# Expert rows of a two-layer mixture network summed by TensorE with diagonal gate blocks

## The chip, the cores and the metric

The kernel runs on one core of one Trainium2 chip. The metric is device time in microseconds (us) of one execution, the median over runs. The engines are TensorE (PE in the profile; its weight loads are PEld), VectorE (DVE), ScalarE (ACT), GpSimd (POOL) and SyncE (SP), with 16 DMA engines.

## The reference

The input is 4 x 256 rows of 256 numbers, handled as eight tiles of 128 rows. Each of two layers first mixes its input by a recurrence over a side input and then runs a feed-forward part; residuals are added. The first layer's part is attention and a mixture of eight experts, two of which serve each row. The second layer's part is a gated product in simulated 8-bit numbers. What the change touches is the seam: the sum over a row's two experts, the residual that goes with it, and the second layer's sigmoid of that sum.

```
        for e in range(E):
            we = jnp.sum(gates * (top_idx == e), axis=-1)
            ye = jax.nn.silu(ht @ w1[e]) * (ht @ w3[e]) @ w2[e]
            out = out + we[:, None] * ye
        return out.reshape(Bx, Sx, Dx) + residual
...
            base = jax.nn.sigmoid(r.astype(jnp.float32)) * (num / jnp.maximum(den, 1e-08))
            out = base * (0.8 + 0.2 * tf)
...
        g = _qlinear(qx, sx, sc, w_gate, up_reorder_index, out_idx=down_reorder_index)
        u = _qlinear(qx, sx, sc, w_up, up_reorder_index, out_idx=down_reorder_index)
        t = jax.nn.silu(g) * u
        qt, st, sct = _reorder_quantize_x(t, down_reorder_index)
        y = _qlinear(qt, st, sct, w_down, down_reorder_index)
...
    x = x + _L0_ffn_ref(_L0_cond_ref(x, fside_BxSxS_0, fside_BxSxS_0, L0_cond_w, L0_cond_u, cond_512), L0_ffn_ln_w, L0_ffn_ff_ln_w, L0_ffn_wq, L0_ffn_wk, L0_ffn_wv, L0_ffn_wo, L0_ffn_gate_w, L0_ffn_w1, L0_ffn_w3, L0_ffn_w2)
    x = x + _L1_ffn_ref(_L1_cond_ref(x, fside_BxSxS_0, fside_BxSxS_0, L1_cond_w, L1_cond_u, cond_512), L1_ffn_w_gate, L1_ffn_w_up, L1_ffn_w_down, L1_ffn_up_reorder_index, L1_ffn_down_reorder_index)
```

Here `r` in the second layer's `sigmoid(r)` is the sum in question.

## The kernel before

The program has one hand-ordered instruction list for each engine; semaphores tie the lists together, and an engine works its list strictly in order. The first layer's recurrence, attention and routing come first. Then a stage of 23 expert blocks (`MT`) writes its result rows to DRAM (`ys_dram`, L1052). In that stage VectorE and ScalarE also prepare the second layer's weights: the last two steps are the folds of the gate weights (`x_in`) and the up weights (`w_up`), `fold_low` on VectorE (L1591).

At about 538 us the second layer begins. GpSimd (L1901) issues 16 indirect DMAs, two for each tile, one for each of a row's two experts. They bring the rows into `y12` (in `areg`). The tiles go in five groups, `GROUPS = ((0, 1), (1, 1), (2, 2), (4, 2), (6, 2))` (first tile, count), with a semaphore `gather_in` for each. For each group the following steps run:

- VectorE `combine` (L1616 to 1623): two fused multiply-adds of 128x256 per tile add gate times expert row into `x1`, which is the buffer `x0` that already holds the residual; the gates are columns 3 and 4 of `gts` (in `rt`). It signals `x1_ready`.
- ScalarE `input_gate` (L1061): the sigmoid of `x1`, read from SBUF.
- VectorE `mix_input` (L1644, 1628 to 1632): times the ratio of the recurrence, row peak and scales. ScalarE `scaled_input` (L1079, 1080) and VectorE `round_input` (L1636, 1637) round to 8-bit values.
- TensorE `quantised_transposes` (L679), ScalarE `copy_qxT` (L1069).
- For each tile TensorE `gate_products` into PSUM `sc2` and `up_products` into `pb2` (both L687, 8 products of 128x352); ScalarE `gate_of_tile`, the Silu (L1090); VectorE `inner_rows` (L1661 and the scale of rows); ScalarE `scaled_inner` (L1097, 1098), VectorE `round_inner` (L1636, 1637), TensorE `inner_transposes` (L726) and `down_quantised` (L736), ScalarE `copy_qtT` (L1121). VectorE `output_rows` (L1686), GpSimd's addition of `x1` (L1907) and a DMA end a tile.

`keep_clock` (L402) issues idle products of zeros of 128x512 on TensorE. `link` is an engine's wait on its own instruction before. ScalarE needs a table load when it goes from Silu to sigmoid and back. Of the PSUM banks, the two halves of `pt2` matter: `pt2[:, 0]` takes the transposes of the inner rows, `pt2[:, 1]` idle products.

Of the kernel before, what the change touches and what calls it, by code (L numbers as in the profile page):

```python
# [13 lines left out]
P = 128  # L14
B, S, D = 4, 256, 256
TT = S // P
NT = B * TT
# [49 lines left out]
def build(nc, t, out):  # L67
    ctx = ExitStack()
    with ctx:
# [6 lines left out]
        def cut(region, offset, count, dt=F32):  # L76
            v = region[:, offset:offset + count]
            return v if dt == F32 else v.bitcast(dt)
# [48 lines left out]
        def recurrence_buffers(base):  # L127
# [20 lines left out]
        y12 = cut(areg, 0, 2 * NT * D).rearrange("p (k i n) -> p k i n", k=2, i=NT)  # L148
        qx = cut(areg, 4224, 2 * D, F16).rearrange("p (k i n) -> p k i n", k=2, i=2)
        qxT = cut(areg, 8576, D, F16).rearrange("p (k c n) -> p k c n", k=2, c=C)  # L150
        qts = [cut(areg, at, INTER // 2, F16) for at in (4864, 14464)]
        qtT = [cut(areg, at, NI * P // 2, F16).rearrange("p (c n) -> p c n", c=NI) for at in (5216, 6240)]
        yo = cut(areg, 5728, 2 * D).rearrange("p (k n) -> p k n", k=2)
# [102 lines left out]
            "w_ready xT_done xT_copied upa_done upb_done silu_a_done silu_b_done inner_a_done inner_b_done "  # L256
            "inner_high inner_low tmi_ready w2hi_done w2lo_done down_done y_copied "

            "x1_ready sgx_ready qx_ready qxT_done qxT_copied gatep_done upp_done gate_ready inner_ready "
            "inv_ready scaled_ready fold_ready fold_high fold_low xinv_ready xout_ready xscaled_ready qt_ready qtT_done qtT_copied dn_done yo_read yo_ready").split()  # L260
        s = {n: sem(n) for n in names}
        s_f = [sem(f"f_in{b}") for b in range(B)]
# [127 lines left out]
        def _(pe):  # L390
# [11 lines left out]
            def keep_clock(bank, count):  # L402

                for _ in range(count):
                    nc.tensor.matmul(bank.rearrange("p (a n) -> p a n", a=4), zeros[:, :],
                                     zeros.rearrange("p (a n) -> p a n", a=1).to_broadcast([P, 4, P]), start=True, stop=True)
# [264 lines left out]
            def quantised_transposes(i):  # L671
                group = [g for g, (first, count) in enumerate(GROUPS) if first <= i < first + count][0]
                pe.wait_ge(s["qx_ready"], group + 1)
                if i >= 1:
                    pe.wait_ge(s["qxT_copied"], i)
                else:
                    pe.wait_ge(s["xT_copied"], MT)
                for c in range(C):
                    last = nc.tensor.transpose(po[:, :].bitcast(F16)[:, c * P:(c + 1) * P], qx[:, i // 2 % 2, i % 2, c * P:(c + 1) * P], identb[:, :])  # L679
                last.then_inc(s["qxT_done"], 1)  # L680
# [59 lines left out]
            pe.wait_ge(s["fold_high"], 2)  # L740
            pe.wait_ge(s["fold_low"], 2)
            pe.wait_ge(s["inner_low"], 2 * MT)
            pe.wait_ge(s["x1_ready"], 1)
            keep_clock(pt2[:, 1, :], 10)
            quantised_transposes(0)
            gate_products(0)
            quantised_transposes(1)
            up_products(0)
            gate_products(1)
            up_products(1)  # L750
            keep_clock(pt2[:, 1, :], 10)
            inner_transposes(0)
            keep_clock(pt2[:, 1, :], 16)
            quantised_transposes(2)
            gate_products(2)
            up_products(2)
            quantised_transposes(3)
            for i in range(3, NT):
                gate_products(i)
                up_products(i)  # L760
                if i + 1 < NT:
                    quantised_transposes(i + 1)
                inner_transposes(i - 2)
                down_quantised(i - 3)
                keep_clock(pt2[:, 1, :], 2)
# [13 lines left out]
        def _(act):  # L779
# [278 lines left out]

            def input_gate(g):

                act.wait_ge(s["x1_ready"], g + 1)  # L1061
                first, count = GROUPS[g]
                nc.scalar.activation(xsig[:, first:first + count, :], x1[:, first:first + count, :], ACT.Sigmoid).then_inc(s["sgx_ready"], 1)

            def copy_qxT(i):
                act.wait_ge(s["qxT_done"], i + 1)
# [97 lines left out]
        def _(dve):  # L1164
# [3 lines left out]
            def link(ins):  # L1168

                links[0] += 1  # L1170
                ins.then_inc(s["dve_link"], 1)
                dve.wait_ge(s["dve_link"], links[0])
# [416 lines left out]
            def fold_low(m):  # L1589
                dve.wait_ge(s["fold_high"], m + 1)  # L1590
                V.scalar_tensor_tensor(w_fold[m][:, 1], fold[m], WS, w_fold[m][:, 0], ALU.mult, ALU.subtract).then_inc(s["fold_low"], 1)  # L1591

            for n in range(MT):
# [9 lines left out]
                    beside_b[n]()  # L1603
                if n == MT - 2:
                    w2_low(MT - 1, (MT - 1) % 2)
            for m in range(2):
                fold_low(m)


            dve.wait_ge(s["xsum_ready"], 1)  # L1610
            dve.wait_ge(s["ratio1_copied"], B)
            dve.wait_ge(s["scale_in"], 32)

            def combine(g):

                first, count = GROUPS[g]  # L1616
                dve.wait_ge(s_g[g], 32 * count)
                for k in range(2):
                    for i in range(first, first + count):
                        last = V.scalar_tensor_tensor(x1[:, i, :], y12[:, k, i, :], gts[:, i, 3 + k:4 + k], x1[:, i, :], ALU.mult, ALU.add)  # L1620
                    if k == 0:
                        link(last)
                last.then_inc(s["x1_ready"], 1)

            def scale_of_rows(at, value, i, n, done, step):

# [59 lines left out]
                V.scalar_tensor_tensor(yo[:, k, :], pw[:, 0:D] if i < NT - 1 else sc2[:, 1, 0:D], rs[:, 7, i:i + 1], srow[:, 2 * INTER:], ALU.mult, ALU.mult)\  # L1686
                    .then_inc(s["yo_read"], 1)

            combine(0)
            mix_input(0)  # L1690
            combine(1)
            round_input(0)
            mix_input(1)
            round_input(1)
            combine(2)
            inner_rows(0)
            inner_rows(1)
            round_inner(0)
            mix_input(2)
            combine(3)  # L1700
            combine(4)
            round_input(2)
            round_inner(1)
            mix_input(3)
# [229 lines left out]
```

## Time and profile before

| what | value |
|---|---|
| median of 3 runs (lowest, highest) | 628.87 us (628.11, 630.49) |
| the profiled execution's own time | 628.96 us |
| its span in the trace | 627.0 us, 10881 instructions |
| busy: PE, PEld, DVE, ACT, POOL | 498.5, 408.3, 500.4, 361.2, 239.3 us |
| second layer, from the last expert row's DMA (L1052) to the end | 538.47 to 627.0 us |
| in 535 to 627 us: combines (L1620), sigmoids (L1063), gathers (L1901) | 16 of 484 ns, 5 of 545 ns, 16 of 1024 ns |

The rows of the trace below are of one execution, and its times are microseconds from the span's start; 1.96 us of the execution's own time lie outside the span. A timeline row gives start, duration, engine, line, operation, result and operands, count, and in brackets how long the engine had been idle and what ended that. "issue" there means that the engine waited for nothing that the profile shows, "remote" a semaphore whose sender the profile does not name. `x` in the rows is the buffer `x0`, `sc`, `pb`, `pt` and `po` are the PSUM banks.

### The profile page before, as it was taken

What the parts mean: (1) busy time and instruction counts of PE and PEld (TensorE: products, weight loads), DVE (VectorE), ACT (ScalarE), POOL (GpSimd) and SP (SyncE); (2) the same over time, 40 slices, a digit from 0 to 9 for tenths busy, and PEclk for the clock granted to TensorE, in tenths of its full rate; (3) what the DMA queues carried; (4) which work ended last, traced back from release to release, by engine and by line L of the source; (5) the groups of instructions that cost most, each with busy time, mean ns of one, the idle gap of its engine ahead of it and who ended that gap; (6) DMA issues with size and microseconds to landing.
All of it is one profiled execution on the core that took longest, in us unless ns stands there. A gap on an engine that the chain in (4) does not pass through costs nothing.

```text
span 627.0 us, 10881 instructions
## 1 busy us (share of the span) xinstructions
PE 498.5 (79%) x3859; PEld 408.3 (65%) x3859; DVE 500.4 (80%) x978; ACT 361.2 (58%) x765; POOL 239.3 (38%) x204
## 2 busy tenths in 40 slices
PE   2011298699999999999649999999999999356884
PEld 1000133368888888887528999999999999223553
DVE  4999877688888888977456978989999899448893
ACT  3336235777777878785217447574565455437762
POOL 3244014844444435540545087542324510360011
PEclk9999999999999999999769999999999999778896
DMA  8300004050000000000249899899869751130001
GB/s 257 142 1 1 0 1 134 1 176 2 1 2 2 1 2 10 27 1 3 66 167 374 283 312 236 276 272 294 277 256 324 283 132 49 53 99 0 9 25 36
DMA packets 36530, 71.87 MB, mean 115 GB/s; under 512 B 5275, under 2 KB 21915, under 8 KB 36219
## 3 DMA queue, kind: packets, MB, share of 16 engines
q10 hardware_dynamic: 15280, 40.77, 19.5%
q1 hardware_dynamic: 18123, 22.26, 10.5%
q0 software_dynamic: 3072, 8.14, 5.1%
q8 instruction: 31, 0.51, 0.4%
q14 instruction: 24, 0.20, 0.1%
HBM read 66.03 MB, written 5.12 MB: 113 GB/s over the span
## 4 chain that ended last, share of the span: by engine, by line
PE 56%; DVE 24%; issue 7%; ACT 6%; DMA 3%; POOL 1%; another core or an unknown queue 1%; SPq 1%; ACTq 0%; DVEq 0%; POOLq 0%; PEldq 0%
PE pw L438 9%; PE pb L438 9%; PE pt L632 6%; PE pb L632 6%; PE sc L479 6%; PE sc L632 6%; PE po L438 4%; PE pt L490 3%; DVE areg L1227 2%; DVE areg L1213 2%; DVE areg L1211 2%; DVE areg L1572 1%; DMA wreg<-in_L_ffn_w 1%; DVE breg L1284 1%
## 5 line engine op out<-in xcount | busy, mean ns | idle before, releaser
L1785 POOL TENSOR_TENSOR breg<-breg,con 128x512 f32<-128x512 f32 x32 | 40.7, 1272 | 81.4 <-ACT breg L883 81.4
L438 PE MATMUL pb<-areg,wreg 128*128 128x512 f16 x240 | 58.3, 379 | 2.0 <-ACT breg L883 1.9
L891 ACT ACTIVATE breg<-breg,mx 128x128 f32<-128x128 f32 (+1 forms) x128 | 56.6, 445 | 2.0 <-DVE mx L1335 2.0
L438 PE MATMUL pw<-areg 128*128 128x256 f16 x406 | 56.5, 273 | 1.3 <-DVE areg L1579 1.3
L1004 ACT CAST areg<-areg 128x512 f16<-128x512 f32 (+1 forms) x46 | 25.8, 564 | 50.8 <-DVE areg L1565 48.8
L479 PE MATMUL sc<-areg,breg 128*128 128x128 f32 (+1 forms) x256 | 48.9, 335 | 6.7 <-DVE mx L1335 5.4
L632 PE MATMUL pb<-areg,wreg 128*128 128x128 f32 x448 | 52.7, 275 | 0.6 <-issue 0.6
L632 PEld LDWEIGHTS pb<-areg,wreg 128*128 128x128 f32 x448 | 51.3, 192 | 0.9 <-issue 0.8
L632 PE MATMUL pt<-areg,wreg 128*128 128x128 f32 x424 | 49.9, 275 | 1.4 <-DMA wreg<-in_L_ffn_w 1.4
L632 PEld LDWEIGHTS pt<-areg,wreg 128*128 128x128 f32 x424 | 48.5, 192 | 1.6 <-DMA wreg<-in_L_ffn_w 1.6
L632 PE MATMUL sc<-areg,wreg 128*128 128x128 f32 x416 | 49.2, 275 | 0.1
L479 PEld LDWEIGHTS sc<-areg,breg 128*128 128x128 f32 x256 | 39.0, 195 | 14.3 <-issue 4.6
L632 PEld LDWEIGHTS sc<-areg,wreg 128*128 128x128 f32 x416 | 47.8, 192 | 0.3 <-issue 0.2
L1827 POOL DMA_INDIRECT areg<-h_dram,row_ids x23 | 28.8, 1251 | 48.1 <-PE po L619 36.4
L1780 POOL TENSOR_TENSOR breg<-breg 128x512 f32<-128x512 f32 x32 | 44.4, 1389 | 4.4
L900 ACT CAST breg<-pt 128x768 f16<-128x768 f32 x32 | 25.5, 797 | 34.4 <-PE pt L490 34.4
L438 PEld LDWEIGHTS pw<-areg 128*128 128x128 f16 x406 | 39.5, 98 | 6.0 <-DVE areg L1579 1.6
L996 ACT ACTIVATE areg<-wreg 128x1792 f16 x23 | 39.2, 1704 | 3.7 <-issue 3.4
L1335 DVE CUSTOM_DVE_ANT_0 breg<-sc,con 128x128 f32<-128x128 f32 (+1 forms) x128 | 38.0, 353 | 2.4 <-PE pt L490 1.5
L438 PEld LDWEIGHTS pb<-areg,wreg 128*128 128x128 f16 x240 | 22.3, 98 | 26.2 <-ACT breg L883 3.4
L415 PE MATMUL sc<-con,areg 128*128 128x128 f32 x16 | 4.5, 435 | 42.3 <-DVE areg L1230 42.3
L1284 DVE TENSOR_TENSOR breg<-pb,con 128x512 f32<-128x512 f32 x40 | 27.5, 687 | 13.1 <-PE pb L438 10.6
(258 smaller groups left out, 1283.6 us busy)
## 6 DMA issues: line engine op xcount, KB each, us to landing
wreg<-in_L_ffn_w ACTq DMA_DIRECT2D x40, 896.0 KB
wreg<-in_L_ffn_w SPq DMA_DIRECT2D x14, 896.0 KB
ys_dram<-areg ACTq DMA_DIRECT2D x23, 128.0 KB
wreg<-in_L_ffn_wq SPq DMA_DIRECT2D x1, 2048.0 KB, 9.2
wreg<-in_L_ffn_wo SPq DMA_DIRECT2D x1, 2048.0 KB, 8.2
areg<-in_fside_BxSxS ACTq DMA_DIRECT2D x4, 256.0 KB, 5.5
x_in<-in_x SPq DMA_DIRECT2D x4, 256.0 KB, 4.6
h_dram<-areg SPq DMA_DIRECT2D x8, 128.0 KB
```

Of the source, the lines that this page charges most:

```text
L438: last = nc.tensor.matmul(bank, w(a), m(b), start=first and k == 0, stop=final and k == 2)
L479: last = nc.tensor.matmul(sc2[:, b, o:o + w], qr[:, buf, b * S + qb * P:b * S + (qb + 1) * P], kT[:, kv, pair * PAIR + b * S:pair * PAIR + ...
L632: last = nc.tensor.matmul(bank[:, j * P:(j + 1) * P], up_w[n % SLOTS_UP][:, m, c, at:at + P], xsT[:, parity, c * P:(c + 1) * P], start=c = ...
L891: last = nc.scalar.activation(pr[:, parity, b, o:o + w], pr[:, parity, b, o:o + w], ACT.Exp, bias=mx[:, parity, k:k + 1], scale=-1.0, accu ...
L900: nc.scalar.copy(pT[:, parity, 0], pt2[:, :, 0:BLK]).then_inc(s["pThi_done"], 1)
L996: nc.scalar.activation(w2s[parity][0].rearrange("p c n -> p (c n)"), wreg[:, bass.ds((e % RING) * WDOWN, WDOWN)], ACT.Copy, scale=WS).then ...
L1004: nc.scalar.copy(hhT[parity][:, 0, lo // P:hi // P, :], inner[:, lo:hi].rearrange("p (c n) -> p c n", n=P))\
L1284: V.tensor_tensor(t1[:, parity, :].rearrange("p (b n) -> p b n", b=2), bank[:, :].rearrange("p (b n) -> p b n", b=2), rope_cos.rearrange(" ...
L1335: last = V.tensor_tensor_reduce(out=pr[:, parity, b, o:o + w], in0=sc2[:, b, o:o + w], in1=mask[:, o:o + w], scale=-SCALE, scalar=3e38, op ...
L1780: G.tensor_tensor(dst, t1[:, parity, :], t2[:, parity, :], ALU.add).then_inc(s["radd_done"], 1)
L1785: G.tensor_tensor(t2[:, parity, :].rearrange("p (b n) -> p b n", b=2), t2[:, parity, :].rearrange("p (b n) -> p b n", b=2), rope_sin.rearr ...
L1827: G.indirect_dma_start(out=xs[n % 4], out_offset=None, in_=h2_dram[:, :], in_offset=bass.IndirectOffsetOnAxis(ap=row_ids[:, n:n + 1], axis ...
```

## The change

The combines leave VectorE. For each tile TensorE now forms the same sum as three fp32 products of 128x256 in one half of `pt2`: a diagonal block of the first gate times the first expert's rows, a diagonal block of the second gate times the second expert's rows, and the identity times `x0`. ScalarE takes the sigmoid straight from that PSUM bank and then copies the sum into `x1`, for GpSimd's addition at the end. `x1_summed` tells ScalarE that a group's sum is done; `x1_ready`, now sent by ScalarE's copy, tells TensorE that the bank is free for the next group. VectorE builds the 16 diagonal blocks with two products of 128x1024 between the two folds, in weight memory that the experts no longer use. The idle products move to `sc2` and `pw`; there are 24 ahead of the first sum.

```diff
+        diag = cut(wreg, RING * WDOWN + 2 * WUP, 2 * NT * P).rearrange("p (k i n) -> p k i n", k=2, i=NT)
...
             pe.wait_ge(s["inner_low"], 2 * MT)
-            pe.wait_ge(s["x1_ready"], 1)
-            keep_clock(pt2[:, 1, :], 10)
+            pe.wait_ge(s["inner_b_done"], MT)
+            pe.wait_ge(s["y_copied"], MT)
+            pe.wait_ge(s["diag_ready"], 1)
+            pe.wait_ge(s["xsum_ready"], 1)
+
+            def sum_rows(g):
+
+                first, count = GROUPS[g]
+                pe.wait_ge(s_g[g], 32 * count)
+                if g >= 1:
+                    pe.wait_ge(s["x1_ready"], g)
+                for j in range(count):
+                    i, bank = first + j, pt2[:, 1, j * D:(j + 1) * D]
+                    nc.tensor.matmul(bank, diag[:, 0, i, :], y12[:, 0, i, :], start=True, stop=False)
+                    nc.tensor.matmul(bank, diag[:, 1, i, :], y12[:, 1, i, :], start=False, stop=False)
+                    last = nc.tensor.matmul(bank, ident, x0[:, i, :], start=False, stop=True)
+                last.then_inc(s["x1_summed"], 1)
+
+            keep_clock(sc2[:, 0, :], 24)
+            sum_rows(0)
+            keep_clock(sc2[:, 0, :], 4)
+            sum_rows(1)
+            keep_clock(sc2[:, 0, :], 6)
             quantised_transposes(0)
             gate_products(0)
             quantised_transposes(1)
             up_products(0)
             gate_products(1)
             up_products(1)
-            keep_clock(pt2[:, 1, :], 10)
+            sum_rows(2)
+            keep_clock(pw[:, :], 4)
             inner_transposes(0)
-            keep_clock(pt2[:, 1, :], 16)
+            sum_rows(3)
+            keep_clock(pw[:, :], 4)
+            sum_rows(4)
+            keep_clock(pw[:, :], 4)
             quantised_transposes(2)
             gate_products(2)
             up_products(2)
             quantised_transposes(3)
+            pe.wait_ge(s["x1_ready"], len(GROUPS))
...
             def input_gate(g):
 
-                act.wait_ge(s["x1_ready"], g + 1)
+                act.wait_ge(s["x1_summed"], g + 1)
                 first, count = GROUPS[g]
-                nc.scalar.activation(xsig[:, first:first + count, :], x1[:, first:first + count, :], ACT.Sigmoid).then_inc(s["sgx_ready"], 1)
+                rows = pt2[:, 1, 0:count * D].rearrange("p (i n) -> p i n", n=D)
+                nc.scalar.activation(xsig[:, first:first + count, :], rows, ACT.Sigmoid).then_inc(s["sgx_ready"], 1)
+                nc.scalar.copy(x1[:, first:first + count, :], rows).then_inc(s["x1_ready"], 1)
...
-            for m in range(2):
-                fold_low(m)
...
+            fold_low(0)
+            dve.wait_ge(s["upb_done"], MT - 2)
+            for k in range(2):
+                last = V.tensor_tensor(diag[:, k], ident.rearrange("p (a n) -> p a n", a=1).to_broadcast([P, NT, P]),
+                                       gts[:, :, 3 + k:4 + k].to_broadcast([P, NT, P]), ALU.mult)
+            last.then_inc(s["diag_ready"], 1)
+            fold_low(1)
...
-            def combine(g):
...
-                        last = V.scalar_tensor_tensor(x1[:, i, :], y12[:, k, i, :], gts[:, i, 3 + k:4 + k], x1[:, i, :], ALU.mult, ALU.add)
...
-            combine(0)
             mix_input(0)
-            combine(1)
             round_input(0)
             mix_input(1)
             round_input(1)
-            combine(2)
             inner_rows(0)
             inner_rows(1)
             round_inner(0)
             mix_input(2)
-            combine(3)
-            combine(4)
```

TensorE's list behind the up products of tile 1, before:

```order
L687 MATMUL pb2<-w_up,areg 128x352 [waits inner_ready]
L687 MATMUL pb2<-w_up,areg 128x352 x7
L405 MATMUL pt2<-zeros 128x512 x10
L726 MATMUL pt2<-identb,areg 88x128 [waits inner_low,qt_ready]
L726 MATMUL pt2<-identb,areg 88x128 x7
L405 MATMUL pt2<-zeros 128x512 x16
L679 MATMUL po<-identb,areg 128x128 [waits qxT_copied,qx_ready]
```

And the same place after (L757 and L758 are the products with the gate blocks, L759 the one with the identity; of each group the first tile is shown):

```order
L688 MATMUL pb2<-w_up,areg 128x352 x7
L757 MATMUL pt2<-areg,wreg 128x256 [waits x1_ready,gather_in2]
L758 MATMUL pt2<-areg,wreg 128x256
...
L406 MATMUL pw<-zeros 128x512 x4
L727 MATMUL pt2<-identb,areg 88x128 [waits inner_low,qt_ready]
L727 MATMUL pt2<-identb,areg 88x128 x7
L757 MATMUL pt2<-areg,wreg 128x256 [waits x1_ready,gather_in3]
...
L406 MATMUL pw<-zeros 128x512 x4
L757 MATMUL pt2<-areg,wreg 128x256 [waits x1_ready,gather_in4]
...
L406 MATMUL pw<-zeros 128x512 x4
L680 MATMUL po<-identb,areg 128x128 [waits qxT_copied,qx_ready]
```

The sums of groups 2, 3 and 4 stand where idle products stood, each behind a wait for ScalarE's copy of the group before.

ScalarE's list from the table load ahead of the sigmoid of group 2 to the copy of the transposes of tile 2, before:

```order
L1063 ACT_TABLE_LOAD
L1063 ACTIVATE breg<-x0 128x512 [waits x1_ready]
L1097 ACTIVATE areg<-areg,rs 128x704 [waits inv_ready]
...
L1121 COPY areg<-pt2 88x1024 [waits qtT_done]
L1079 ACTIVATE breg<-breg,rs 128x256 [waits qx_ready,xinv_ready]
...
L1063 ACTIVATE breg<-x0 128x512 [waits x1_ready] x2
L1138 ACT_TABLE_LOAD
L1138 ACTIVATE tf<-con 128x1
L1069 COPY areg<-po 128x256 [waits upp_done,qxT_done]
```

And after:

```order
L1091 ACT_TABLE_LOAD
L1091 ACTIVATE breg<-pt2 128x512 [waits x1_summed]
L1092 COPY x0<-pt2 128x512
L1126 ACTIVATE areg<-areg,rs 128x704 [waits inv_ready]
...
L1150 COPY areg<-pt2 88x1024 [waits qtT_done]
L1108 ACTIVATE breg<-breg,rs 128x256 [waits qx_ready,xinv_ready]
...
L1091 ACTIVATE breg<-pt2 128x512 [waits x1_summed]
L1092 COPY x0<-pt2 128x512
L1091 ACTIVATE breg<-pt2 128x512 [waits x1_summed]
L1092 COPY x0<-pt2 128x512
L1167 ACT_TABLE_LOAD
L1167 ACTIVATE tf<-con 128x1
```

Each sigmoid has a copy of the same bank behind it, and the two last sigmoids are apart.

## Rows read from the trace of the kernel before

**Rows 1.** The page's head: the span.
```profile
span 627.0 us, 10881 instructions
```

**Rows 2.** Chain of waits, 530 to 630 us: start, us, what.
```profile
555.57 7.19 another core or an unknown queue
```

**Rows 3.** Timeline, 536 to 560 us: the last fold and the start of tile 0.
```profile
540.25 1.63 DVE L1591 SCALAR_TENSOR_TENSOR w_up<-breg,w_up 128x1408 f16<-128x1408 f32 x1 [1.54 <-ACT w_up L1013]
...
546.01 1.00 DVE L1620 SCALAR_TENSOR_TENSOR x<-areg,rt,x 128x256 f32<-128x256 f32 x2 [4.14 <-DMA areg<-ys_dram,sloti]
...
547.16 4.02 PE L405 MATMUL pt<-zeros 128*128 128x512 f16 x10 [9.15 <-DVE x L1620]
...
551.02 0.28 PE L679 MATMUL po<-identb,areg 128*128 128x128 f16 x2
...
551.33 0.37 ACT L1069 COPY areg<-po 128x256 f16<-128x256 f16 x1 [1.04 <-PE po L679]
```

**Rows 4.** Timeline, 551 to 565 us: first products of tiles 0 and 1, and their readers.
```profile
551.76 1.37 PE L687 MATMUL sc<-x_in,areg 128*128 128x352 f16 x8 [0.46 <-ACT areg L1069]
...
554.04 1.36 PE L687 MATMUL pb<-w_up,areg 128*128 128x352 f16 x8
...
555.67 0.85 ACT L1090 ACTIVATE areg<-sc,rs 128x704 f32<-128x704 f32 x1 [1.49 <-remote]
...
557.55 2.53 PE L687 MATMUL sc<-x_in,areg 128*128 128x352 f16 x8 [2.15 <-issue]
...
563.20 0.95 DVE L1661 SCALAR_TENSOR_TENSOR areg<-pb,rs,areg 128x704 f32<-128x704 f32 x1 [7.63 <-remote]
...
564.24 0.85 ACT L1090 ACTIVATE areg<-sc,rs 128x704 f32<-128x704 f32 x1 [6.75 <-remote]
```

**Rows 5.** Timeline, 564 to 583 us: from up products of tile 1 to L1661 of tile 2.
```profile
564.21 2.53 PE L687 MATMUL pb<-w_up,areg 128*128 128x352 f16 x8 [4.13 <-DVE areg L1661]
...
568.51 0.63 ACT L1063 ACTIVATE breg<-x 128x512 f32<-128x512 f32 x1
...
569.20 0.88 ACT L1097 ACTIVATE areg<-areg,rs 128x704 f32<-128x704 f32 x1
...
571.69 1.01 ACT L1121 COPY areg<-pt 88x1024 f16<-88x1024 f16 x1 [0.84 <-PE pt L726]
...
574.55 0.63 ACT L1063 ACTIVATE breg<-x 128x512 f32<-128x512 f32 x1
...
576.90 1.28 ACT L1138 ACT_TABLE_LOAD   x1
...
578.31 0.35 ACT L1069 COPY areg<-po 128x256 f16<-128x256 f16 x1
...
578.72 2.53 PE L687 MATMUL sc<-x_in,areg 128*128 128x352 f16 x8 [0.82 <-ACT areg L1069]
...
582.66 0.95 DVE L1661 SCALAR_TENSOR_TENSOR areg<-pb,rs,areg 128x704 f32<-128x704 f32 x1 [1.52 <-ACT areg L1090]
```

**Rows 6.** Costliest groups by line, 535 to 627 us: the combines.
```profile
L1620 DVE SCALAR_TENSOR_TENSOR x<-areg,rt,x 128x256 f32<-128x256 f32 x16 | 7.2, 484 | 4.3 <-DMA areg<-ys_dram,sloti 4.1
```

**Rows 7.** Groups by line and shape, whole span: prices of near kin.
```profile
L479 PE MATMUL sc<-areg,breg 128*128 128x256 f32 x128 | 39.1, 388 | 0.0
...
L1224 DVE TENSOR_TENSOR areg<-areg 128x1024 f32<-128x1024 f32 x4 | 6.0, 1500 | 0.1
...
L1026 ACT ACTIVATE areg<-pb 128x512 f32<-128x512 f32 x8 | 4.8, 597 | 8.4 <-PE pb L632 8.3
```

**Rows 8.** Windows: us, busy time (instructions) of each engine, TensorE's clock, DMA, GB/s.
```profile
core 0: us, PE busy (x) PEld busy (x) DVE busy (x) ACT busy (x) POOL busy (x), PEclk, DMA share, GB/s
...
560.00:565.00 5.00, 0.87 (x4) 0.43 (x4) 1.77 (x2) 0.76 (x1) 1.54 (x2) 0.50 0.28 80
565.00:570.00 5.00, 4.44 (x16) 1.80 (x14) 3.56 (x12) 4.46 (x7) 0.00 (x0) 0.73 0.00 0
```

**Rows 9.** Timeline, 369.5 to 377 us, in the expert stage.
```profile
371.74 0.27 PE L438 MATMUL pw<-areg 128*128 128x256 f16 x1
...
375.44 0.45 ACT L966 COPY areg<-pw 128x352 f16<-128x352 f16 x1 [3.62 <-remote]
```

More of the change, by code:

```diff
@@ L257, in build @@
             "inner_high inner_low tmi_ready w2hi_done w2lo_done down_done y_copied "
-            "x1_ready sgx_ready qx_ready qxT_done qxT_copied gatep_done upp_done gate_ready inner_ready "
+            "x1_ready x1_summed diag_ready sgx_ready qx_ready qxT_done qxT_copied gatep_done upp_done gate_ready inner_ready "
             "inv_ready scaled_ready fold_ready fold_high fold_low xinv_ready xout_ready xscaled_ready qt_ready qtT_done qtT_copied dn_done yo_read yo_ready").split()
@@ L1605, in _ @@
                     w2_low(MT - 1, (MT - 1) % 2)
-            for m in range(2):
-                fold_low(m)
-            dve.wait_ge(s["xsum_ready"], 1)
+            fold_low(0)
[5 more added lines that the diff above has]
+            fold_low(1)
             dve.wait_ge(s["ratio1_copied"], B)
             dve.wait_ge(s["scale_in"], 32)
-            def combine(g):
[L1616 to L1619, printed above, removed]
-                        last = V.scalar_tensor_tensor(x1[:, i, :], y12[:, k, i, :], gts[:, i, 3 + k:4 + k], x1[:, i, :], ALU.mult, ALU.add)
-                    if k == 0:
-                        link(last)
-                last.then_inc(s["x1_ready"], 1)
             def scale_of_rows(at, value, i, n, done, step):
```

## The prediction, made before the changed kernel ran

> **What bounds the kernel now.** I first read the span: 627.0 us [rows 1], 1.96 us less than the 628.96 us of the same profiled execution, whose time is 0.09 us above the median of 628.87. The edit begins where the first layer ends, at about 538 us, so I then read the chain of waits from 530 us. One piece of it is odd: for 7.19 us the chain stands at "another core or an unknown queue" [rows 2]. The timeline shows what that is. TensorE runs the first products of the second layer promptly: gate products of tile 0 from 551.76 to 553.13, up products of tile 0 from 554.04 to 555.40, gate products of tile 1 from 557.55 to 560.08. But those who wait for their ends start much later: ScalarE's Silu at 555.67, VectorE's product L1661 at 563.20, ScalarE's second Silu at 564.24 [rows 4]. I call these **late ends**: 2.5, 7.8 and 4.2 us between the recorded end of a product and its reader's start. Up products of tile 1 (L687, 564.21) come behind L1661.
>
> The late ends lie inside the stretch in which GpSimd issues its 16 gathers; GpSimd is busy for 1.54 us between 560 and 565 us and not at all between 565 and 570, where the DMA share is 0.00 and nothing is late any more [rows 8]. The one other place like it that I found is in the expert stage, also beside gathers: a product that ended at 372.01 released a copy on ScalarE only at 375.44 [rows 9]. What causes them the trace does not show.
>
> From 563 us on, two hand-overs decide: what ScalarE does ahead of its copy L1069 of 578.31, and then the gate products of tile 2 at 578.72, Silu, and L1661 of tile 2 at 582.66 [rows 5]. Behind it VectorE and ScalarE hand each tile to and fro, and the edit takes nothing out of that. So I price the edit by what it does to 582.66 and carry the difference to the end one for one.
>
> **The change, part by part.**
>
> *Removed from VectorE: the combines.* 16 instructions, 7.2 us in all [rows 6]. Four of them (2 at 546.01 [rows 3] and 2 more for tile 1) stand ahead of sigmoids in the start phase; the other 12 are done while VectorE has 7.63 us of waiting ahead of 563.20 [rows 4], or beside ScalarE. On the path they are worth only what the sums that replace them do not cost.
>
> *Added to VectorE: the gate blocks.* Two fp32 products of 128x1024 between the two folds. The nearest row, of this shape with fp32 operands and result, gives 1.50 us [rows 7], and I take it; what the broadcast operands change no row shows, and a third less or more moves the end of the folds by 1 us. The fold L1591 of 540.25 had stood idle for 1.54 us, so the first folds end at 538.71 [rows 3]; with 3.0 us in between, the second ends at 543.3 instead of 541.88.
>
> *Added ahead of TensorE's first transposes.* Queued on TensorE behind its new waits are 24 idle products in place of 10, then all of the second layer. The other new waits (`inner_b_done`, `y_copied`, `xsum_ready`) stand on work that is over before the folds are, so the fold at 543.3 is the last. Ten idle products took 4.02 us [rows 3], 0.40 each, and behind them the clock was back at its high level: the gate products took 1.37 us there [rows 4] and 2.53 where it was low [rows 5]. So I take nine at 0.40 and fifteen at half of that: 6.6 us, until 549.9. Sums of tile 0 are three fp32 products of 128x256 at 0.39 each [rows 7], 1.2 us: 551.1, against combines that ended at 547.0. The sigmoid is **4.1 us late** there, and so are the transposes of 551.02, at 555.1. This delay is covered by the late ends if they last as long as before: L1661 of tile 0 could not start ahead of 563.20 anyway, and with the delay its gate and up products end at about 558 and 560. Were that cover gone, it would cost its 4.1 us against a start that nothing else holds up; that is the first rival's case.
>
> *The combined rows of tiles 2 to 7 move from VectorE, where they lay beside other work, into a chain between two engines.* There is one PSUM bank for the sums. So ScalarE's sigmoid and copy of a group must end before TensorE may sum the next, and ScalarE's list goes on in order. Step by step, with the first L1661 at 563.20 as before:
> - Up products of tile 1 end at 566.75 [rows 5]. Sums of tiles 2 and 3 are six products, 2.3 us at the high clock and 4.7 at the low one. The clock is granted 0.50 from 560 to 565 and 0.73 from 565 to 570 [rows 8], so I take 3.0: 569.7. The sigmoid started at 568.51 before [rows 5], so +1.2.
> - Sigmoid 0.63 [rows 5], copy 0.60 by the row of a PSUM read of this shape [rows 7]: ScalarE's scaling L1097 starts at 571.0 instead of 569.20. From there to the next sigmoid at 574.55 took 5.35 us, of which 0.84 was waiting ahead of the copy of 571.69 [rows 5]; that wait now ends in time, so 4.5: the sigmoid of tiles 4 and 5 is at 575.5, since its sums (started at about 571.3, behind the transposes) are ready. With its copy, 576.7.
> - Only now may TensorE sum tiles 6 and 7: 2.3 and 0.2 of hand-over, 579.2. Sigmoid and copy: 580.4. Table load 1.28 [rows 5], with its small activation 1.5 in all: 581.9, and the copy L1069 ends at 582.3 where it was 578.66. That is **+3.6**.
> - A gain comes with it. Gate products of tile 2 took 2.53 us at the low clock [rows 5]; 1.37 is the price at the high one [rows 4]. With sums and four idle products just ahead of it, as the ten were ahead of tile 0, I take the high clock: gate 582.3 to 583.7, up to 585.0, L1661 of tile 2 at 585.1 instead of 582.66, **+2.4**.
>
> Sum: 628.96 + 2.4 = **631.4**. Bounds: if the sums of both groups run at the low clock, +1.7 and +2.4, of which some is hidden, so up to 635; if the late ends stop a little sooner, up to 3 us is given back, so down to 628.5.
>
> Edits with one answer: the sigmoid from PSUM costs what it did (0.63 against 0.60 for a PSUM read of that shape); two small copies of the start phase lie inside the late ends; the wait for all five groups ahead of gate products of tile 3 has been met by 580.4; gathers, table loads and outputs are the same in number.
>
> **Rivals.**
>
> *The late ends do not come back.* They hit fp16 products that read SBUF beside the gathers; the trace has no case of the same products some 4 us later, and none on fp32 sums. Against it: the gathers are where they were, and the expert stage shows the same beside gathers. Without them: transposes of tile 0 at 555.1, its gate products to 557.2, its up products 3.0 us behind the transposes as before, to 559.5, L1661 at 560, 3 us sooner; a gate block of tile 1 and its up products, 1.4 us each, to 562.5. Sums of tiles 2 and 3 to 564.8, sigmoid and copy to 566.0, ScalarE's list of 4.5 to 570.5, sigmoid and copy 571.7, sums 574.2, sigmoid and copy 575.4, table load 576.9, copy L1069 577.3, gate products 578.7, up products 580.1: L1661 of tile 2 between there and 581.1 instead of 582.66, so **627**, with 624 to 630.5 as its own range (the chain of the one bank still eats most of it). The page "SBUF — State Buffer" of the Trainium skill, section "Who interferes with whom", states that a DMA never contends with a compute engine; by that rule the gathers need not be what makes the ends late, and this rival would stand higher. The rows of 375.44 and 563.20 show late ends only beside gathers, and I follow them.
>
> *Slower: the sums themselves end late.* Place: sums of tiles 0 and 1 run between 550 and 554, inside the gathers. If the end of the sums of tile 1 reaches ScalarE only when the gathers are over, at 563.5, the 4.0 us from the end of the combines to the transposes [rows 3] put those of tile 1 at 567.5, and TensorE's list holds the up products of tile 0 behind them: 569.3 for L1661 of tile 0, +6.1. From there as in the forecast: **637.5**, from 634 to 640. It decides against the forecast from the point at which that end is later than some 557 us. For it: the late ends fall in just this stretch. Against it: the transposes of tile 0 at 551.02 had their reader 0.03 us after their end [rows 3], inside the gathers too.
>
> **How the numbers follow.** Forecast 0.42, no late ends 0.32, late sums 0.14; 0.12 is for what the walk misses, mostly that VectorE's shorter list lets later tiles start sooner than I carry. A measurement of this kernel tells about 0.5% from no change: below 625.7 or above 632.0. Forecast: 0.24 within, 0.18 slower. First rival: 0.12 faster, 0.20 within. Second: 0.14 slower. The rest: 0.08 faster, 0.04 slower. That is 0.20 faster, 0.44 within, 0.36 slower. The range of 624.5 to 637.5 leaves out the upper third of the second rival and most of the rest, under 0.2. The forecast's own range is 628.5 to 635.
>
> **What would show it.** In the changed kernel's timeline: the second fold ends at about 543; first sums at about 550; L1661 of tile 0 at 563 (late ends back) or 560 (gone) or 569 (late sums); the gap between the sigmoid of tiles 4 and 5 and the last sums filled by the copy; the last sigmoid at about 579; L1661 of tile 2 at 585, 580.5 or 591. The prediction is wrong if the sums of tiles 4 to 7 are ready ahead of ScalarE in spite of the one bank, or if the tiles behind tile 2 do not follow L1661 of tile 2 one for one.

## The result, and the profile after

The changed kernel takes 635.06 us in the median of 10 runs (633.24 to 635.81); the kernel before, run beside it, 628.49 us (625.25 to 630.73). The ratio is 1.0102, with a 95% interval of 1.0076 to 1.0128: slower by 1%. The profiled execution took 635.74 us. Its page:

```profile
span 633.9 us, 10993 instructions
...
PE 510.7 (81%) x3917; PEld 418.0 (66%) x3917; DVE 495.9 (78%) x964; ACT 363.0 (57%) x770; POOL 240.9 (38%) x204
```

VectorE is 4.5 us less busy (500.4 before) and TensorE 12.2 us more. Of the 6.9 us between the two spans, 1.9 lie ahead of the edit: the last expert row's DMA (the issue at L1052, L1079 in the changed kernel) starts at 538.47 before and at 540.34 after. That start differs between 537.5 and 540.3 in the profiles of all kernels here, those with the edit and those without, so it is not the edit's. From here on I count from that start where kernels are compared. In the timeline of the changed kernel, 536 to 572 us (start, duration, engine, line, what; in brackets the idle time before and what ended it):

```profile
540.50 2.35 DVE L1638 TENSOR_TENSOR wreg<-con,rt 128x1024 f32<-128x1024 f32 x2
...
542.77 1.01 POOL L1918 DMA_INDIRECT areg<-ys_dram,sloti  x1 [27.40 <-DMA ys_dram<-areg]
542.77 1.65 DVE L1620 SCALAR_TENSOR_TENSOR w_up<-breg,w_up 128x1408 f16<-128x1408 f32 x1
...
544.63 7.71 PE L406 MATMUL sc<-zeros 128*128 128x512 f16 x24 [4.74 <-DVE w_up L1620]
...
553.04 0.59 PE L759 MATMUL pt<-x,con 128*128 128x256 f32 x2
...
553.67 0.38 ACT L1091 ACTIVATE breg<-pt 128x256 f32<-128x256 f32 x1 [10.28 <-PE pt L759]
...
555.40 0.59 PE L759 MATMUL pt<-x,con 128*128 128x256 f32 x2
...
557.50 0.28 PE L680 MATMUL po<-identb,areg 128*128 128x128 f16 x2 [0.21 <-issue]
...
561.26 0.38 ACT L1091 ACTIVATE breg<-pt 128x256 f32<-128x256 f32 x1 [4.81 <-remote]
...
565.56 0.37 ACT L1098 COPY areg<-po 128x256 f16<-128x256 f16 x1 [3.65 <-remote]
...
565.99 2.53 PE L688 MATMUL sc<-x_in,areg 128*128 128x352 f16 x8 [8.20 <-ACT areg L1098]
...
570.70 0.95 DVE L1683 SCALAR_TENSOR_TENSOR areg<-pb,rs,areg 128x704 f32<-128x704 f32 x1 [3.04 <-PE pb L688]
```

The sums of tile 0 are on time: they end at 553.63, and their sigmoid starts at 553.67. The sums of tile 1 end at 555.99 by the record (L759 of 555.40), but their sigmoid starts only at 561.26: 5.3 us late. The transposes of tile 0 end at 557.78 and their copy starts at 565.56: 7.8 us late. The trace has the semaphore events of these two ends at 561.24 and 565.54, so it is the signal that comes late and not its reader. So the late ends of [rows 4] are back, but on the steps ahead of the first gate products, where everything of tile 0 is queued behind them, and no longer on those products. The first product of VectorE, now L1683, is at 570.70, against 563.20 in [rows 4]: 30.4 us behind the last expert row's DMA instead of 24.7. The windows of the same stretch (columns as in [rows 8]) show TensorE empty beside the last gathers, and its clock gone to the lower level:

```profile
core 0: us, PE busy (x) PEld busy (x) DVE busy (x) ACT busy (x) POOL busy (x), PEclk, DMA share, GB/s
557.50:560.00 2.50, 0.28 (x2) 0.11 (x2) 0.00 (x0) 0.00 (x0) 1.89 (x3) 0.94 0.39 111
560.00:562.50 2.50, 0.00 (x0) 0.00 (x0) 0.79 (x2) 0.65 (x2) 1.89 (x3) 0.50 0.38 105
```

And the timeline of the stretch that answers to [rows 5], 572 to 592 us:

```profile
572.91 0.59 PE L757 MATMUL pt<-areg,wreg 128*128 128x256 f32 x2
...
575.06 0.59 PE L759 MATMUL pt<-x,con 128*128 128x256 f32 x2
...
576.01 0.60 ACT L1091 ACTIVATE breg<-pt 128x512 f32<-128x512 f32 x1
...
576.51 0.58 ACT L1092 COPY x<-pt 128x512 f32<-128x512 f32 x1
...
582.29 0.67 PE L757 MATMUL pt<-areg,wreg 128*128 128x256 f32 x2 [0.42 <-ACT x L1092]
...
585.15 0.60 ACT L1091 ACTIVATE breg<-pt 128x512 f32<-128x512 f32 x1 [3.01 <-PE pt L759]
...
588.06 1.37 PE L688 MATMUL sc<-x_in,areg 128*128 128x352 f16 x8 [1.97 <-ACT areg L1098]
...
590.72 0.95 DVE L1683 SCALAR_TENSOR_TENSOR areg<-pb,rs,areg 128x704 f32<-128x704 f32 x1 [4.48 <-ACT areg L1119]
```

This is the chain of the one bank: the last sums start at 582.29 when ScalarE's copy ends, and the last sigmoid waits 3.01 us for them. The product of tile 2 is at 590.72, 50.4 us behind the DMA instead of 44.2.

### The profile page after: what moved, and what is told of

The parts are those of the page before. It is cut to its first block and busy times, and to the rows that moved or that the text cites. A ratio compares the mean times of both kernels' runs of the same rounds, so it can differ in the third digit from the quotient of the medians.

```text
span 633.9 us, 10993 instructions
## 1 busy us (share of the span) xinstructions
PE 510.7 (81%) x3917; PEld 418.0 (66%) x3917; DVE 495.9 (78%) x964; ACT 363.0 (57%) x770; POOL 240.9 (38%) x204
## 3 DMA queue, kind: packets, MB, share of 16 engines
q1 hardware_dynamic: 18123, 22.26, 10.4%
```

## The experiments

In the table, "tile 0" and "tile 2" are the start of VectorE's inner product (L1661 in the kernel before) of that tile, less the start of the last expert row's DMA in the same profile. The ratio is to the kernel before, run on the same chip; behind the median stands the number of runs. In all 14 profiles the span ends 42.9 to 44.6 us behind that product of tile 2.

| run | median us (runs) | ratio, 95% interval | tile 0 | tile 2 |
|---|---|---|---|---|
| before (first profile) | 628.49 (10) | 1 | 24.7 | 44.2 |
| after | 635.06 (10) | 1.0102 (1.0076 to 1.0128) | 30.4 | 50.4 |
| first_by_vector | 630.25 (10) | 1.0037 (1.0005 to 1.0069) | 22.9 | 47.0 |
| rest_by_vector | 632.15 (6) | 1.0080 (1.0054 to 1.0107) | 30.4 | 49.8 |
| before_held_gathers | 625.86 (10) | 0.9961 (0.9937 to 0.9985) | 17.2 | 40.8 |
| after_held_gathers | 631.02 (10) | 1.0067 (1.0039 to 1.0094) | 21.1 | 46.7 |
| before_short_pause | 618.80 (4) | 0.9872 (0.9835 to 0.9910) | 17.2 | 35.5 |
| before_held_last_four | 623.26 (6) | 0.9947 (0.9929 to 0.9965) | 18.9 | 36.0 |
| after_held_10_idle | 626.17 (10) | 0.9991 (0.9963 to 1.0019) | 18.7 | 42.7 |
| first_by_vector_two_banks | 628.53 (10) | 1.0013 (0.9991 to 1.0034) | 22.3 | 44.1 |
| after_short_pause | 627.41 (10) | 0.9994 (0.9967 to 1.0021) | 21.7 | 43.3 |
| after_mended | 624.36 (10) | 0.9942 (0.9914 to 0.9970) | 17.7 | 37.2 |
| two_banks_short_pause | 621.28 (4) | 0.9888 (0.9837 to 0.9939) | 16.4 | 37.6 |
| before_pause_after_four | 625.65 (10) | 0.9966 (0.9930 to 1.0002) | 19.9 | 41.7 |

### Which half of the change costs: the first two tiles or the rest

Two kernels put one half of the combining back on VectorE. First the half of tiles 0 and 1:

```diff
-            keep_clock(sc2[:, 0, :], 24)
-            sum_rows(0)
-            keep_clock(sc2[:, 0, :], 4)
-            sum_rows(1)
-            keep_clock(sc2[:, 0, :], 6)
+            pe.wait_ge(s["x1_ready"], 1)
+            keep_clock(sc2[:, 0, :], 10)
...
+            combine(0)
             mix_input(0)
+            combine(1)
             round_input(0)
```

> The changed kernel, but tiles 0 and 1 (groups 0 and 1) are combined by VectorE as before; TensorE sums only tiles 2 to 7. Theory 1 (the sums of tiles 0 and 1 signal their end late, beside the gathers, and that is most of the loss): L1661 of tile 0 comes back to about 563 us, and the time to 629 to 631 us, what is left being the chain of the one bank. Theory 2 (the loss is the chain sum, sigmoid, copy, next sum on tiles 2 to 7): the time stays at 634 us or more.

It took 630.25 us, 0.4% over the kernel before, as theory 1 had it. Its timeline, 562 to 593 us:

```profile
563.03 0.95 DVE L1696 SCALAR_TENSOR_TENSOR areg<-pb,rs,areg 128x704 f32<-128x704 f32 x1 [8.24 <-remote]
...
570.78 0.60 ACT L1092 ACTIVATE breg<-pt 128x512 f32<-128x512 f32 x1 [1.96 <-PE pt L759]
...
576.99 0.67 PE L757 MATMUL pt<-areg,wreg 128*128 128x256 f32 x2 [1.30 <-ACT x L1093]
...
579.86 0.60 ACT L1092 ACTIVATE breg<-pt 128x512 f32<-128x512 f32 x1 [3.01 <-PE pt L759]
...
582.76 2.04 PE L688 MATMUL sc<-x_in,areg 128*128 128x352 f16 x8 [1.97 <-ACT areg L1099]
...
587.10 0.95 DVE L1696 SCALAR_TENSOR_TENSOR areg<-pb,rs,areg 128x704 f32<-128x704 f32 x1 [6.16 <-issue]
```

Tile 0 is back at 563; the late ends are again on its gate and up products. The chain is there as well: from tile 0 to tile 2 it takes 24.1 us, against 19.5 before. The first sums run at the low clock (granted 0.50 from 566 to 568 us), the last ones wait 1.30 us for the copy, and the gate products of tile 2, which the prediction had at the high clock, take 2.04 us. At tile 2 the run is 2.8 us behind the kernel before, close to the 2.4 that the prediction had for the chain, but that is chance: the chain cost 4.6 us here, and tile 0 came 1.8 us sooner. Then the other half, tiles 2 to 7 back on VectorE:

```diff
-            sum_rows(2)
-            keep_clock(pw[:, :], 4)
+            keep_clock(pw[:, :], 10)
             inner_transposes(0)
-            sum_rows(3)
-            keep_clock(pw[:, :], 4)
-            sum_rows(4)
-            keep_clock(pw[:, :], 4)
+            keep_clock(pw[:, :], 16)
...
             round_input(1)
+            combine(2)
             inner_rows(0)
             inner_rows(1)
             round_inner(0)
             mix_input(2)
+            combine(3)
+            combine(4)
```

> The other half: TensorE sums tiles 0 and 1 as in the changed kernel, with its 24 idle products; tiles 2 to 7 are combined by VectorE as before. Theory 1: L1661 of tile 0 stays at 568 to 571 us and the time at 632 to 635 us. Theory 2: the time is back at 628 to 629.5 us.

It took 632.15 us, as theory 1 had it again. In its timeline the sigmoid of tile 1 waits as in the changed kernel, and the two late ends come out within 0.8 us of each other:

```profile
562.10 0.38 ACT L1091 ACTIVATE breg<-pt 128x256 f32<-128x256 f32 x1 [7.80 <-remote]
...
562.87 0.37 ACT L1098 COPY areg<-po 128x256 f16<-128x256 f16 x1
...
587.58 0.95 DVE L1695 SCALAR_TENSOR_TENSOR areg<-pb,rs,areg 128x704 f32<-128x704 f32 x1 [2.55 <-issue]
```

So the larger part of the loss is the first two tiles, and the chain of the rest is a second part of its own.

### Are the gathers what makes the ends late

The same hold in both kernels, on GpSimd's list:

```diff
             for g in range(len(GROUPS)):
+                if g == 3:
+                    pool.wait_ge(s["upp_done"], 2)
                 gather_group(g)
```

> The kernel before, but GpSimd holds the eight gathers of tiles 4 to 7 until the up products of tile 1 have signalled their end; so the first products of tiles 0 and 1 run with no gather after about 551 us. If gathers make the ends late: no late end from 553 us on, L1661 of tile 0 at 556 to 558 us instead of 563, and the time 2 to 6 us lower unless the held rows arrive last. If the late ends belong to the products themselves (their place behind idle products, the low clock): L1661 of tile 0 stays at 563 us and the time is the same or higher, as the held rows then come some 15 us later.

> The changed kernel with the same hold of the gathers of tiles 4 to 7. If gathers make the ends late: the sums of tile 1 are read at about 556 us instead of 561, L1661 of tile 0 is at 561 to 563 us instead of 570.7, and the time is 627 to 631 us. If not: sums of tile 1 are read 5 us late as now and the time is 635 us or more.

With the eight gathers out of the way no end of these products was late in either. The kernel before, 545 to 583 us:

```profile
557.21 0.95 DVE L1661 SCALAR_TENSOR_TENSOR areg<-pb,rs,areg 128x704 f32<-128x704 f32 x1 [0.29 <-issue]
...
572.26 1.80 DVE L1620 SCALAR_TENSOR_TENSOR x<-areg,rt,x 128x256 f32<-128x256 f32 x4 [3.46 <-DMA areg<-ys_dram,sloti]
...
580.81 0.95 DVE L1661 SCALAR_TENSOR_TENSOR areg<-pb,rs,areg 128x704 f32<-128x704 f32 x1 [1.83 <-ACT areg L1090]
```

Tile 0 came 7.5 us sooner, and 3.46 us of that were spent again waiting for the held rows. The changed kernel, 553 to 559 us:

```profile
554.27 0.37 ACT L1098 COPY areg<-po 128x256 f16<-128x256 f16 x1 [0.77 <-PE po L680]
...
558.64 0.95 DVE L1683 SCALAR_TENSOR_TENSOR areg<-pb,rs,areg 128x704 f32<-128x704 f32 x1 [1.65 <-PE pb L688]
```

Its transposes of tile 0 end at 554.23 and are read at 554.27. Tile 0 came 9.3 us sooner and the median fell by some 4 us (the ratio from 1.0102 to 1.0067). The gathers are what makes the ends late; whether it is their issue on GpSimd or their transfers, no run here parts. The page "SBUF — State Buffer" of the Trainium skill, section "Who interferes with whom", states that a DMA never contends with a compute engine; the recorded products do keep their pace beside the gathers (8 in 1.36 us in [rows 4]), so the rule is not against these rows, but what reaches the next engine is late all the same.

With late ends gone from both, the changed kernel is still 3.9 us behind at tile 0 (21.1 against 17.2): the start delay, which the prediction had put at 4.1.

### How long a pause it takes

```diff
+                if g == 3:
+                    pool.wait_ge(s["gatep_done"], 1)
```

> The kernel before, with GpSimd pausing behind the eighth gather only until the gate products of tile 0 have signalled their end (some 2 to 3 us). If a pause lets what piles up in TensorE's signals run empty and it takes eight gathers or more in a row to pile up again: no late ends, L1661 of tile 0 at 17 to 18 us behind the last expert row's DMA (24.7 before), the last rows land some 5 us sooner than with the long hold, and the time is 1 to 3 us under the long hold's 625.9 us. If any gather beside the first products makes their ends late: L1661 of tile 0 at 22 to 25 us behind that DMA and 627 us or more.

```profile
552.86 1.17 POOL L1901 DMA_INDIRECT areg<-ys_dram,sloti  x1 [1.57 <-PE sc L687]
...
555.20 0.95 DVE L1661 SCALAR_TENSOR_TENSOR areg<-pb,rs,areg 128x704 f32<-128x704 f32 x1 [0.29 <-issue]
...
573.52 0.95 DVE L1661 SCALAR_TENSOR_TENSOR areg<-pb,rs,areg 128x704 f32<-128x704 f32 x1 [1.55 <-issue]
```

With a pause of 1.57 us tile 0 stands where the long hold had put it. The time fell to 618.80 us, 1.3% under the kernel before. The size was a miss: I had expected 1 to 3 us under the long hold and it was 7 (by the ratios 5.6), since tile 2 came 5.3 us sooner with the rows there in time. Holding only the last four (`if g == 4`, until `upp_done` 2):

> The kernel before, with only the last four gathers (tiles 6 and 7) held until the up products of tile 1 have signalled their end, so that twelve run in a row, to about 556 us. If the late ends last as long as the row of gathers does: ends of the first gate and up products are late by 2 to 4 us and L1661 of tile 0 stands 19 to 21 us behind the last expert row's DMA, between the 17.2 with the hold of eight and the 24.7 without. If the lateness has its own length of some 10 us once begun: 24 to 25 us.

Tile 0 came at 18.9 and the median was 623.26 us: the late ends last about as long as the row of gathers does. (The profiled execution, 620.17 us, was the quickest of the six, so tile 2 at 36.0 is not that of the median.) And a pause behind the fourth gather (`if g == 2`, until `x1_ready` 2):

> The kernel before, with GpSimd pausing behind the fourth gather instead, until VectorE has combined tile 1 (some 4 us); twelve gathers then run in a row from about 550 to 565 us. If what makes ends late piles up over a row of gathers and a pause empties it: the first products, which run beside the first seven of that row, end on time; L1661 of tile 0 at about 20 us behind the last expert row's DMA, held there by the combine of tiles 2 and 3 that stands ahead of it, and L1661 of tile 1 within 3 us of it; 619 to 623 us. If it depends on the number of gathers since the first, pause or not: the gate products of tile 1 end late, and L1661 of tile 1 comes at 27 us or later.

```profile
551.17 0.98 POOL L1901 DMA_INDIRECT areg<-ys_dram,sloti  x1 [3.50 <-DVE x L1620]
...
559.61 0.85 ACT L1090 ACTIVATE areg<-sc,rs 128x704 f32<-128x704 f32 x1 [3.08 <-remote]
...
566.75 0.95 DVE L1661 SCALAR_TENSOR_TENSOR areg<-pb,rs,areg 128x704 f32<-128x704 f32 x1 [4.88 <-remote]
```

Tile 0 came at 19.9 as expected, but tile 1 at 27.2: its gate products had ended at 557.96 and were read at 559.61. That speaks against a pile that a pause of 3.5 us empties; but counting gathers from the first one fails too, since with the short pause of 1.57 us the products beside the tenth to twelfth gather were on time. What sets the onset stays open. The time, 625.65 us, missed the 619 to 623 expected.

### What the change costs with its first ends on time

> The changed kernel with the short pause of GpSimd behind the eighth gather (until the gate products of tile 0 have signalled their end), nothing else. What is left of its loss without late ends is then seen against the 618.8 us that the kernel before takes with the same pause. From the earlier runs: L1661 of tile 0 at 21 us behind the last expert row's DMA (17.2), the chain of sums then 20 us to L1661 of tile 2 at 41 (35.5), so some 6 us slower than the kernel before with the pause: 624 to 626 us. If the late ends were all of the loss: 618 to 620.

It took 627.41 us, a little above the range expected and 8.6 us above the kernel before with the same pause (each measured against the kernel before: 0.9994 and 0.9872). From its timeline:

```profile
559.57 1.02 POOL L1918 DMA_INDIRECT areg<-ys_dram,sloti  x1 [6.98 <-PE sc L688]
...
561.88 0.95 DVE L1683 SCALAR_TENSOR_TENSOR areg<-pb,rs,areg 128x704 f32<-128x704 f32 x1 [1.65 <-PE pb L688]
...
568.79 0.60 ACT L1091 ACTIVATE breg<-pt 128x512 f32<-128x512 f32 x1 [1.60 <-remote]
...
575.01 0.67 PE L757 MATMUL pt<-areg,wreg 128*128 128x256 f32 x2 [1.31 <-ACT x L1092]
```

Tile 0 is 4.5 us behind (21.7 against 17.2), and the chain from tile 0 to tile 2 takes 21.6 us against 18.3: the copy keeps the last sums waiting for 1.31 us, and the sums of tiles 2 and 3 fell beside the later gathers: they end at 566.93 and their sigmoid starts at 568.79, a late end that costs 1.60 more. So the 8.6 us are not quite free of late ends. The parts were then taken away one at a time. Fewer idle products, with the long hold:

```diff
-            keep_clock(sc2[:, 0, :], 24)
+            keep_clock(sc2[:, 0, :], 10)
```

> The changed kernel with the hold of the last eight gathers, and 10 idle products instead of 24 ahead of the first sum. If the 24 idle products are what delays the start once late ends are gone: sums of tile 0 begin 3 us sooner behind the last expert row's DMA, and the time falls by 2 to 3 us from the 631.0 us with the hold alone, to 628 to 629. If the clock is then low at the first products, half of that or nothing.

Tile 0 came 2.4 us sooner (18.7), and the time fell by 4.9 us to 626.17, more than expected: the hold ends with the up products of tile 1, so the held rows came sooner too. A second bank for the sums of tiles 4 and 5, in the kernel that combines tiles 0 and 1 on VectorE (the idle products, which had used that bank, move to `pb` behind a wait for `inner_ready`):

```diff
-                if g >= 1:
-                    pe.wait_ge(s["x1_ready"], g)
+                if g == 4:
+                    pe.wait_ge(s["x1_ready"], 3)
...
-                    i, bank = first + j, pt2[:, 1, j * D:(j + 1) * D]
+                    i, bank = first + j, (pw[:, :] if g == 3 else pt2[:, 1, :])[:, j * D:(j + 1) * D]
```

> Tiles 0 and 1 combined by VectorE, as in the run of that name (630.25 us), and the sums of tiles 4 and 5 go to another PSUM bank, so that no sum waits for the copy of the group just ahead. If the chain of the one bank is what is left of the loss: L1661 of tile 2 comes 2 to 2.5 us sooner behind the last expert row's DMA than its 47.0 us, and the time is 627.5 to 628.5 us. If ScalarE's own copies are the loss: it stays at 46 to 47 us and 630.

```profile
567.61 0.60 ACT L1093 ACTIVATE breg<-pt 128x512 f32<-128x512 f32 x1
...
572.94 0.59 PE L757 MATMUL pt<-areg,wreg 128*128 128x256 f32 x2
573.10 0.58 ACT L1094 COPY x<-pw 128x512 f32<-128x512 f32 x1
...
575.73 0.60 ACT L1093 ACTIVATE breg<-pt 128x512 f32<-128x512 f32 x1 [2.05 <-PE pt L759]
```

The last sums (572.94) no longer wait for the copy of the group ahead, which starts behind them. Tile 2 is at 44.1 instead of 47.0, as expected, and the time 628.53 us. But the bank has only part of these 2.9 us. Tile 0 itself came 0.6 sooner. From tile 0 to the sigmoid of tiles 2 and 3 it takes 6.5 us instead of 7.7, where the bank plays no part: the first sums ran at a higher clock (granted 1.00 from 566 to 568 us, 0.50 in `first_by_vector`). From that sigmoid to the last one it takes 8.1 us (567.61 to 575.73) instead of 9.1 (570.78 to 579.86), and this 1.0 us is what the second bank shows. ScalarE's three copies of 0.58 us stay in the way; no run here takes them out. The way from tile 0 to tile 2 is still 21.9 us against 19.5 before: that the time comes out level with the kernel before is owed to tile 0, 2.4 us sooner than there. The last two kernels put the mends together; in `after_mended` odd groups use the second bank.

> The changed kernel with three mends: the short pause, 10 idle products ahead of the first sum instead of 24, and the sums going to two PSUM banks in turn. If start delay (2.4 us) and one bank (some 2 us) are the two other costs: 619.5 to 621.5 us, so still not under the kernel before with the pause (618.8). If summing on TensorE is worth something by itself once nothing hinders it: under 618 us.

> Tiles 0 and 1 by VectorE, tiles 2 to 7 summed by TensorE in two PSUM banks, with the short pause. L1661 of tile 0 as in the kernel before with the pause (17.2 us behind the last expert row's DMA), L1661 of tile 2 at 37 to 38 (35.5): 620 to 621.5 us. If VectorE's shorter list pays for the chain: 618 us or less.

The second took 621.28 us, as expected. The first gave 624.36 us in the median, above its range; its profiled execution was one of the quicker (620.17 us, of 619.65 to 625.00), with tile 0 at 17.7 and tile 2 at 37.2, so its rows do not show where the median's other 4 us are. Neither median is under the 618.80 us of the kernel before with the short pause, the lowest found. With four runs of each, `two_banks_short_pause` (0.9888) and that kernel (0.9872) are not told apart.

## Why the prediction was right or wrong

The time lies in the range of 624.5 to 637.5 and on the side that had a chance of 0.36; the likeliest case, 631.4, was the wrong one. What ran was the second rival, put at 637.5 with a chance of 0.14. The forecast's own range went to 635, but for sums at the low clock, and they ran at the high one: that the time ends up beside that bound does not speak for the forecast.

- **Late ends: the step that failed.** The sum took "the first L1661 at 563.20 as before", with the start delay under the cover of late ends on the same products. The late ends moved to the sums of tile 1 (5.3 us) and the transposes of tile 0 (7.8 us), and tile 0 was 5.6 us later behind the DMA. The rival had it in that place and at +6.1, in part by luck: it put the reading of the sums of tile 1 at 563.5, 25.0 us behind the DMA, and it came 20.9 us behind; the late transposes of tile 0, which the rival did not have, made up for the rest. In `rest_by_vector` those sums were read 24.3 us behind, with tile 0 at the same 30.4. I had weighed against it the transposes of 551.02, which were read on time inside the gathers [rows 3]. But the kernel before had an end on time at 551.30 and late ones from 553.13 on, 10.4 and 12.2 us behind its first gather:

```profile
540.89 1.87 POOL L1901 DMA_INDIRECT areg<-ys_dram,sloti  x1 [27.52 <-DMA ys_dram<-areg]
```

In the changed kernel the sums of tile 0, on time, end 10.9 us behind its own first gather of 542.77, and those of tile 1, late, 13.2. Both rows fit the place in the row of gathers and not the sort of product; that this place alone does not set the onset, the pause behind the fourth gather shows.
- **Start delay.** Forecast: folds end 4.8 us behind the DMA, sums of tile 0 ready 4.1 us later than the combines were. Measured: 4.1 (the blocks took 2.35 us together, not 3.0), 24 idle products 7.71 us, not 6.6; sums ready at 13.3 us instead of 8.5, 4.8 later. The delay without cover was 3.9 and 4.5 us in the two kernels that show it.
- **Price of the sums.** Six fp32 products took 2.59 us at the high clock (from 572.91 to where the idle products begin), 0.43 each; the 0.39 from [rows 7] was the mean duration of one row, and a product stands in two rows that overlap (0.59 us for the pair of 572.91).
- **Chain of the one bank.** Right in kind, as the wait of 582.29 and the run with two banks show, with 1.0 us for the bank itself. In the changed kernel itself it hides: tile 0 to tile 2 takes 20.0 us against 19.5 before, not 21.9, mostly because the high clock had come back before the first sums (granted 1.00 from 570 us on) instead of during them. In the kernel before, up products of tile 1 and gate products of tile 2 took 2.53 us each; in `before_held_last_four`, where both took 1.37, the same way without sums on TensorE took 17.0 us, so at the high clock the chain costs about 3.0.
- **Gate products of tile 2 at the high clock.** 1.37 us in the changed kernel, as forecast. The reason given, sums and four idle products just ahead, does not carry: with the same ahead of them they took 2.04 us in `first_by_vector`.
- **One for one to the end.** 6.2 us at tile 2 became 5.0 at the end, so 1.2 came back.
- **The first rival** (no late ends) did not run by itself. `after_short_pause` is nearest to it, and its price holds there: 627.41 us against 627, tile 0 at 21.7 us behind the DMA against 21.5. But the kernel before gains more from the same pause, so against that the change costs more than without it: 8.6 us instead of 6.6.

## What to carry to other kernels

When a wait has no releaser in the trace, move what runs beside it before changing what waits: here a pause of 1.57 us in a row of gathers was worth 8.6 us (627.41 to 618.80), with no change to the work. A sum moved from an engine with idle time to one that must hand it to a third engine adds hand-overs; count them on every tile, with the bank that they share. And when a stall covers an edit's cost, look at where the stall begins in time, since the edit may move other steps into it.

## What the runs showed of the hardware

- Beside GpSimd's indirect DMAs, issued every 1.25 us, the end of TensorE's products reached ScalarE and VectorE 1.4 to 8.3 us late (least in `first_by_vector`, 554.49 to 555.89; most in `rest_by_vector`, 553.83 to 562.10), while the recorded products kept their pace. Hand-overs that start at ScalarE were prompt: in the changed kernel the sigmoid of 561.26 ends at 561.64, and VectorE follows at 561.68. In a first row of 8 gathers no end was more than 0.4 us late; with 16 it began some 11 to 13 us after the first; with 12 behind a pause, already at the sixth or seventh; and in a second row of 8 behind a pause single ends were late by 1.9 us (`after_short_pause`, 566.93 to 568.79) and 1.7 (`after_mended`, 563.69 to 565.42, below). In the expert stage of the kernel before, a row of ten gathers starts at 360.18: an end of 366.49 was read at 366.52, that of 372.01 only at 375.44 [rows 9]. It hit fp16 products, transposes and fp32 sums alike. Why, no run here tells; the ends of products are modelled in the profile, so what is sure is that the signals were late.

```profile
565.42 1.01 ACT L1151 COPY areg<-pt 88x1024 f16<-88x1024 f16 x1 [1.55 <-remote]
```

- A sigmoid that reads PSUM took 0.60 us for 128x512, one from SBUF 0.63 [rows 5]; a copy of the same shape from PSUM 0.58.
